# A first stage that takes over the targets and the weight scaling, split semaphores for small loads, and a score drain that starts three rounds early

### What is the reference?

```python
h = jnp.maximum(_layernorm(x, axis=-1), 0.0)
# graph layer (W, attn): adj is 2048 x 2048, h is 2048 x 256
h = h @ W;  s1 = h @ a1;  s2 = h @ a2
e = leaky_relu(s1[:, None] + s2[None, :], 0.2)
e = where(adj > 0, e, -9e15)
x = x + elu(softmax(e, axis=1) @ h)
h = jnp.maximum(_layernorm(x, axis=-1), 0.0)
# attention layer: targets h_target (2048 x 256), sources h
hs = layer_norm(h, ln1);  ht = layer_norm(h_target, ln1)
q = (ht @ Wq + bq) / sqrt(32);  k = hs @ Wk + bk;  v = hs @ Wv + bv     # 8 heads of 32
probs = softmax(where(adj != 0, q k^T, -1e30))
ht = layer_norm(ht + (probs v) @ Wo + bo, ln2)
x = x + ht + gelu(ht @ W1) @ W2
```

### Which lines change?

`small_in` is split by purpose, the small loads are put into another order, and the first adjacency tile is loaded behind those of the targets and the key and value weights. The high parts of the scaled key and value weights are made by ScalarE (`W_high`) and the low parts by VectorE (`W_low`); GpSimd no longer makes either. The target statistics, their turning and the query projection stand in the first stage and ahead of the graph loop. The first edge mask stands between two pairs of the first stage. ScalarE makes the exponential of a joined tile before its linear part. Three score rounds instead of two stand in the last steps of the graph loop, from the step of the last tile but one on, and four rounds lead the third stage instead of five.

```diff
@@ -73,8 +73,8 @@
 
 QUAD = 4
 ROUNDS = UNITS
-LEAD_ROUNDS = 5
-EARLY_ROUNDS = 2
+LEAD_ROUNDS = 4
+EARLY_ROUNDS = 3
 
 
 def build(nc, x, adj, nodemask, W0, attn0, h_target, ln1_scale, ln1_bias, Wq, bq, Wk, bk, Wv, bv, Wo, bo,
...
@@ -264,30 +265,44 @@
                 after(sp, E_step, (t - X_SLOTS) * POST + 1)
                 sp.dma_start(x_tile[:, t % X_SLOTS, :], x[t * P:(t + 1) * P, :]).then_inc(x_loaded[t % X_SLOTS], 16)
 
+            def load_row(dst, v, arrived):
+                sp.dma_start(dst[:], v.rearrange("(a d) -> a d", a=1).broadcast_to([P, D])).then_inc(arrived, 16)
+
+            def load_col(dst, v, arrived):
+                with nc.allow_non_contiguous_dma(reason="a few thousand single values, once"):
+                    sp.dma_start(dst[:], v.rearrange("(c p) -> p c", p=P)).then_inc(arrived, 16)
+
+            def load_weight(dst, w, arrived):
+                sp.dma_start(dst[:, :, 0:D], w.rearrange("(c p) n -> p c n", p=P)).then_inc(arrived, 16)
+
             xv = x.rearrange("(g t p) d -> g p t d", p=P, t=XG)
-            for g in range(2):
+            def load_group(g):
                 sp.dma_start(x_in_rows[:, XG * g:XG * (g + 1), :], xv[g]).then_inc(x_in[g], 16)
-            sp.dma_start(w0[:, :, 0:D], W0.rearrange("(c p) n -> p c n", p=P)).then_inc(w0_in, 16)
+
+            load_group(0)
+            load_weight(w0, W0, w0_in)
             for i in range(2):
                 sp.dma_start(att[:, i, :], attn0[i * D:(i + 1) * D, :].rearrange("d o -> o d").broadcast_to([P, D])).then_inc(w0_in, 16)
-            for g in range(2, NT // XG):
-                sp.dma_start(x_in_rows[:, XG * g:XG * (g + 1), :], xv[g]).then_inc(x_in[g], 16)
+            for g in range(1, NT // XG):
+                load_group(g)
+            sp.dma_start(target_rows[:], h_target.rearrange("(t p) d -> p t d", p=P)).then_inc(target_in, 16)
+            load_row(ln1s, ln1_scale, target_in)
+            load_row(ln1b, ln1_bias, target_in)
+            load_col(node_i, nodemask, node_in)
+            sp.dma_start(node_rows_i[0:2, :], nodemask.rearrange("(a n) -> a n", a=1).broadcast_to([2, N])).then_inc(node_in, 16)
+            load_col(ln1s_col, ln1_scale, key_value_in)
+            load_col(ln1b_col, ln1_bias, key_value_in)
+            load_weight(wk, Wk, key_value_in)
+            load_weight(wv, Wv, key_value_in)
             load_adj(0)
-            for dst, w in ((wk, Wk), (wv, Wv), (wq, Wq)):
-                sp.dma_start(dst[:], w.rearrange("(c p) n -> p c n", p=P)).then_inc(small_in, 16)
-            for dst, v in ((ln1s, ln1_scale), (ln1b, ln1_bias), (bvr, bv), (bkr, bk)):
-                if dst is bkr:
-                    sp.wait_ge(A_proj, PAIRS)
-                sp.dma_start(dst[:], v.rearrange("(a d) -> a d", a=1).broadcast_to([P, D])).then_inc(small_in, 16)
-                if dst is ln1b:
-                    sp.dma_start(node_rows_i[0:2, :], nodemask.rearrange("(a n) -> a n", a=1).broadcast_to([2, N])).then_inc(small_in, 16)
-                    sp.dma_start(target_rows[:], h_target.rearrange("(t p) d -> p t d", p=P)).then_inc(small_in, 16)
-                    with nc.allow_non_contiguous_dma(reason="a few thousand single values, once"):
-                        for col, whole_v in ((bq_col, bq), (ln1s_col, ln1_scale), (ln1b_col, ln1_bias), (node_i, nodemask)):
-                            sp.dma_start(col[:], whole_v.rearrange("(c p) -> p c", p=P)).then_inc(small_in, 16)
-                    load_adj(1)
-                    for t in range(X_SLOTS):
-                        load_x(t)
+            load_col(bq_col, bq, query_in)
+            load_weight(wq, Wq, query_in)
+            load_row(bvr, bv, query_in)
+            load_adj(1)
+            for t in range(X_SLOTS):
+                load_x(t)
+            sp.wait_ge(A_proj, PAIRS)
+            load_row(bkr, bk, bias_in)
             for t in range(2, NT):
                 load_adj(t)
                 if t > X_SLOTS:
@@ -324,15 +339,8 @@
                 pool.wait_ge(A_var, g + 1)
                 pool.tensor_tensor(rstd[:, at], mv[:, at, 1:2].rearrange("p k o -> p (k o)"), minus_half[:, 0:XG], ALU.pow).then_inc(A_root, 1)
 
-            pool.wait_ge(small_in, SMALL)
+            pool.wait_ge(node_in, 32)
             pool.tensor_scalar(node[:], node_i[:], 1, None, ALU.is_equal).then_inc(node_made, 1)
-            pool.tensor_scalar(bq_col[:], bq_col[:], -QSCALE, None, ALU.mult).then_inc(bq_scaled, 1)
-            pool.wait_ge(nodes_made, 2)
-            pool.tensor_scalar(nodes[0:2, :], node_rows_i[0:2, :], 1, None, ALU.is_equal).then_inc(nodes_made, 1)
-            for i, (w, scaled) in enumerate(((wk, straight), (wv, bent))):
-                for c in range(KC):
-                    pool.tensor_scalar(scaled[:, c, :], w[:, c, :], ln1s_col[:, c:c + 1], None, ALU.mult).then_inc(weights_scaled, 1)
-
             def queries():
                 pool.wait_ge(Q_var, 1)
                 pool.tensor_tensor(trstd[:], tmv[:, :, 1:2].rearrange("p k o -> p (k o)"), minus_half[:, 0:TT], ALU.pow).then_inc(Q_root, 1)
@@ -345,17 +353,10 @@
                 pool.wait_ge(Q_affine, 2)
                 pool.tensor_tensor(targets[:], target_rows[:], node[:, 0:TT].rearrange("p (t o) -> p t o", o=1).broadcast_to(wide), ALU.mult).then_inc(Q_affine, 1)
 
-            def key_value_weights():
-
-                pool.wait_ge(weights_scaled, 2 * KC)
-                for i, (scaled, part_a, part_b) in enumerate(((straight, wk_a, wk_b), (bent, wv_a, wv_b))):
-                    pool.tensor_scalar(part_a[:], scaled[:], 1.0, None, ALU.mult).then_inc(weight_parts_made, 1)
-                    pool.wait_ge(weight_parts_made, 2 * i + 1)
-                    pool.tensor_tensor(part_b[:], scaled[:], part_a[:].bitcast(F32), ALU.subtract).then_inc(weight_parts_made, 1)
-
             def biases():
 
                 pool.wait_ge(W_copied, 1)
+                pool.wait_ge(bias_in, 16)
                 pool.tensor_scalar(turned_a[:], joined[:], 1.0, None, ALU.mult).then_inc(bias_made, 1)
                 pool.tensor_scalar(bk_a[:], bkr[:], 1.0, None, ALU.mult).then_inc(bias_made, 1)
                 pool.wait_ge(bias_made, 2)
@@ -374,8 +375,11 @@
                             done += 1
                             pool.wait_ge(bias_made, done)
 
-            key_value_weights()
             queries()
+            pool.wait_ge(query_in, 48)
+            pool.tensor_scalar(bq_col[:], bq_col[:], -QSCALE, None, ALU.mult).then_inc(bq_scaled, 1)
+            pool.wait_ge(nodes_made, 2)
+            pool.tensor_scalar(nodes[0:2, :], node_rows_i[0:2, :], 1, None, ALU.is_equal).then_inc(nodes_made, 1)
             biases()
             pool.wait_ge(A_normed, NT)
             pool.wait_ge(A_proj, PAIRS)
...
@@ -461,7 +465,7 @@
 
             def turn_biases():
 
-                pe.wait_ge(small_in, SMALL)
+                pe.wait_ge(key_value_in, 64)
                 pe.wait_ge(A_hT, PAIRS)
                 for i, w in enumerate((wk, wv)):
                     for c in range(KC):
@@ -479,6 +483,7 @@
             def project_queries():
                 pe.wait_ge(Q_copied, 1)
                 pe.wait_ge(W_copied, 1)
+                pe.wait_ge(query_in, 48)
                 for m in range(KC):
                     for c in range(KC):
                         last = pe.matmul(pt[:, 0, m * ROWS:(m + 1) * ROWS], wq[:, c, m * P:(m + 1) * P], targetT[:, c, :], start=(c == 0), stop=(c == KC - 1))
@@ -530,7 +535,8 @@
                     pe.wait_ge(E_rows_a, t + 1)
                     pe.wait_ge(E_rows_b, t + 1)
                     if t == 0:
-                        pe.wait_ge(weight_parts_made, PREPARED)
+                        pe.wait_ge(W_high, 2 * KC)
+                        pe.wait_ge(W_low, 2 * KC)
                         pe.wait_ge(nodes_made, 3)
                         pe.wait_ge(bias_made, BIASED)
                         pe.wait_ge(Q_copied, 1)
@@ -594,7 +600,7 @@
                 if u == 0 and c == 0:
                     pe.wait_ge(values_ready, 2)
                     pe.wait_ge(E_value, NT)
-                    pe.wait_ge(E_bent, NT)
+                    pe.wait_ge(E_straight, NT)
                 if c == 0:
                     after(pe, C_unscaled, u - 1)
                 wait_copied(pe, u, c)
@@ -616,6 +622,8 @@
                 if g >= 2:
                     spread_group(g - 2)
             turn_biases()
+            turn_targets()
+            project_queries()
 
             for s in B_STEPS:
                 turn_weights(s, 0)
@@ -624,11 +632,8 @@
                 turn_weights(s, 1)
                 weigh(s, 0)
                 project_rows(s - 2)
-                if s == -1:
-                    turn_targets()
-                    project_queries()
-                if s >= NT:
-                    score_round(s - NT)
+                if s >= NT - 1:
+                    score_round(s - (NT - 1))
 
             for n in C_STEPS:
                 turn_probs(n - 1, 1)
...
```

(83 more changed lines are left out.)

### What did one profiled run look like?

One profiled execution on the slowest core, in us unless ns is written; L12 is line 12 of the kernel. 1 busy time (PEld: TensorE's weight loads), 2 busy tenths in 40 slices (PEclk: granted clock), 3 DMA queues, 4 the chain that ended last, 5 costly groups with the idle time before them and its releaser, 6 DMA issues.

```text
span 381.4 us, 6750 instructions; the slowest of 8 cores (375.9 to 381.4 us)
## 1 busy us (share of the span) xinstructions
PE 309.6 (81%) x2592; PEld 273.2 (72%) x2592; DVE 256.9 (67%) x555; ACT 200.4 (53%) x310; POOL 94.4 (25%) x101
## 2 busy tenths in 40 slices
PE   0299500189899999999999999774699999999977
PEld 0189400178899999999999999651277777788766
DVE  2773682619988889999888765425677777843463
ACT  1134330058777777777777773210456676677240
POOL 5220498995000000000000000211991000000020
PEclk9999955579999999999999999955589999999989
DMA  6964033203363333333320000006000000000000
GB/s 147 267 135 156 15 110 110 110 0 126 135 184 115 123 124 125 124 113 94 103 82 15 2 0 3 0 0 222 0 2 0 3 3 2 2 2 3 0 0 29
DMA packets 14163, 26.54 MB, mean 70 GB/s; under 512 B 3762, under 2 KB 11826, under 8 KB 12082
## 3 DMA queue, kind: packets, MB, share of 16 engines
q1 hardware_dynamic: 14132, 26.11, 21.7%
HBM read 25.85 MB, written 0.26 MB: 68 GB/s over the span
## 4 chain that ended last, share of the span: by engine, by line
PE 76%; POOL 8%; DVE 6%; DMA 4%; issue 3%; ACT 2%; SPq 1%; DVEq 0%; POOLq 0%
PE pa L513 23%; PE pt L429 10%; PE pa L603 8%; PE pq L429 7%; PE pt L546 6%; PE pq L590 6%; PE pq L450 4%; DMA x_in_rows<-in_x 3%; PE pt L552 3%; PE pt L678 2%; DVE ring L953 2%; POOL straight L334 2%; PE pa L687 2%; PE pa L575 1%; POOL nodes L331 1%
## 5 line engine op out<-in xcount | busy, mean ns | idle before, releaser
L513 PE MATMUL pa<-proj_a,weight_a 128*128 128x256 f32 x256 | 75.0, 293 | 1.3 <-issue 1.3
L513 PE MATMUL pa<-proj_b,weight_a 128*128 128x256 f32 x256 | 72.3, 282 | 0.0
L513 PE MATMUL pa<-proj_a,weight_b 128*128 128x256 f32 x256 | 72.3, 282 | 0.0
L885 DVE TENSOR_TENSOR weight_b<-pq,weight_a 128x1024 fp32r<-128x1024 f32 x32 | 39.1, 1223 | 16.4 <-ACT weight_a L724 16.4
L513 PEld LDWEIGHTS pa<-proj_a,weight_a 128*128 128x128 f32 x256 | 48.9, 191 | 1.5 <-issue 1.5
L513 PEld LDWEIGHTS pa<-proj_b,weight_a 128*128 128x128 f32 x256 | 49.0, 191 | 0.0
L513 PEld LDWEIGHTS pa<-proj_a,weight_b 128*128 128x128 f32 x256 | 48.9, 191 | 0.0
L387 POOL TENSOR_TENSOR brstd<-own_var,minus_half 128x1 f32<-128x1 f32 x16 | 8.8, 551 | 142.5 <-DVE own_var L914 142.5
L953 DVE CUSTOM_DVE_ANT_0 ring<-pq,mask,least 128x512 f32<-128x512 f32 x48 | 33.2, 747 | 15.9 <-PE pq L590 15.9
L790 ACT ACTIVATE ring<-ring,least 128x1024 f32<-128x1024 f32 x32 | 37.0, 1159 | 12.1 <-DVE least L953 12.1
L876 DVE CUSTOM_DVE_ANT_0 edge<-s_row,edge_mask 128x2048 f32<-128x2048 f32 x16 | 37.8, 2363 | 0.3 <-DVE mask L866 0.2
(11 more groups left out here) (166 smaller groups left out, 592.9 us busy)
## 6 DMA issues: line engine op xcount, KB each, us to landing
adj_in<-in_adj SPq DMA_DIRECT2D x16, 1024.0 KB, 4.9
x_in_rows<-in_x SPq DMA_DIRECT2D x4, 512.0 KB, 10.1
x_tile<-in_x SPq DMA_DIRECT2D x16, 128.0 KB, 2.1
w<-in_L_gnn_W SPq DMA_DIRECT2D x2, 1024.0 KB, 7.6
w<-in_L_gnn_W SPq DMA_DIRECT2D x1, 256.0 KB, 8.0
att<-in_L_gnn_attn SPq DMA_DIRECT2D x2, 128.0 KB, 9.4
wk<-in_L_gnn_Wk SPq DMA_DIRECT2D x1, 256.0 KB
wv<-in_L_gnn_Wv SPq DMA_DIRECT2D x1, 256.0 KB
```

What stands on the lines that cost most here:

```text
L513: last = pe.matmul(pa[:, t % 2, 0:D], weights[:, h, k * P:(k + 1) * P], rows[:, j, :], start=(j == 0 and i == 0), stop=(j == NT - 1 and i ...
L885: dve.tensor_tensor(weight_b[:, h, :], pq[:, h, :], weight_a[:, h, :].bitcast(F32), ALU.subtract).then_inc(B_b, 1)
```

### How long did it take before?

| | before |
|---|---|
| time, median of 3 runs | 383.95 us (381.24 to 383.96) |
| the profiled execution's own time | 383.18 us |
| span of its slowest core | 381.4 us |
| TensorE matmul busy | 309.6 us (81%) |
| VectorE busy | 256.9 us (67%) |
| ScalarE busy | 200.4 us (53%) |
| GpSimd busy | 94.4 us (25%) |
| TensorE busy from 40 to 60 us, and from 60 to 71 us | 3.58 us, 0.00 us |
| TensorE busy from 229 to 262 us, and from 262 to 275 us | 25.32 us, 6.42 us |
| granted TensorE clock in these four stretches | 0.69, 0.50, 0.80, 0.50 |

### Faster or slower?

Run time went down by 4.2%.

The kernel after takes 367.02 us as the median of 4 runs (366.31 to 367.53), against 383.94 us; the ratio is 0.958, with a 95% interval of 0.953 to 0.962. It is 16.9 us faster, where 40 us were forecast, and lies above the range.

The account below looks back on a forecast made before the run. The prediction took TensorE's waits for other engines as the limit where the change acts. It summed 25 us ahead of the graph loop and 15 us behind it to 40 us saved: 344 us, range 336 to 354.

Parts of the forecast that it names:

- both mechanisms: Ahead of the graph loop, GpSimd's chain leaves TensorE's path; behind it, fewer score rounds wait for VectorE: 25 and 15 us.
- the front: Up to the first weighing: scaling and target work leave the path, weighing starts near 61 us, 25 us gained after a ramp.
- the drain and the third stage: Score rounds before the steady part: some 16 us saved, less about 1 us for one more steady round, 15 us.
- an estimated 5 us: First stage: added to the score row's 42.2 us because VectorE copies pairs out before the next statistics.
- The point the gain was counted from: First weighing before the change, taken as 88.32 us; expected near 61 us after, 27 us earlier.
- From the whole row to the first weighing: VectorE's masks, edge masks, low key and value weights and first low weights, from 47 us on: about 14 us.
- the ramp: At the first weighing: may take 2 us of the 27 us by which it starts earlier, leaving 25 us.
- The number of pitches saved in the drain: Score rounds 4.93 us apart, each waiting for VectorE; about three such pitches go, some 16 us.
- The cost in the third stage: Steady part: one more score round runs there, for about 1 us.
- The way to a slower kernel: 16 graph steps each grow 3 us through ScalarE's swapped linear passes: 48 us against 40, near 392 us; slower 0.02.

### Why was the prediction wrong?

The direction and both mechanisms were right, both sizes were too large: 25 us were forecast for the front (all that lies ahead of the graph loop) and 9.3 us came (at the second half of the second tile's weighing), 15 us for the drain and the third stage and 7.6 us came.

- **The main cause: what the first stage loses.** The forecast named the right mechanism (VectorE copies pairs out before the next statistics) and put an estimated 5 us on it, without a working. The score row came 14.8 us later: it was whole at 57.04 us instead of 42.20 us. With the statistics of the third and fourth group of x and the normalising of the third put back ahead of the first copies, and the target work kept ahead of the last normalising, the row was whole at 47.89 us and the kernel took 355.6 us instead of 367.0 us. In the kernel after, each group pays the whole round from copy over statistics, GpSimd's root and normalising to the first turn, and TensorE stands still meanwhile: its waits for the normalising rose from 5.4 to 16.3 us. It then comes back at a lower granted clock (0.83 on the mean of the stretch, against 1.00 before). From 44.60 to 48.00 us it was 0.51, the lower of the two levels (1.2 GHz), and the two pair projections of the third group took 5.26 us there, where the same 16 instructions took 3.65 us before:

```profile
44.60:48.00 3.40, 3.40 (x10) 2.71 (x9) 0.00 (x0) 0.60 (x1) 3.40 (x1) 0.51 0.00 0
```
```profile
44.65 5.26 PE L454 MATMUL pq<-w,hT 128*128 128x258 f32 x16
```
```profile
31.77 3.65 PE L450 MATMUL pq<-w,hT 128*128 128x258 f32 x16
```

  With the target work also moved behind the last normalising, the row was whole at 41.33 us, so order and target work together account for the whole delay. Against that run, the way from the turning of the second group to the whole row took 40.74 us instead of 24.50 us: 11.6 us of the growth are idle time of TensorE, and 4.6 us longer busy time of the same 124 matmuls.
- **Target work in the first stage.** The forecast set no price on it. Moving it behind the last normalising was worth nothing in the order of the kernel after (367.1 us), where the row came 1.5 us earlier and the loss behind it ate that up; with the order put right it was worth 2.6 us (353.0 against 355.6 us).
- **The point the gain was counted from.** The forecast took 88.32 us as the first weighing. That is the first one that the chain of waits lists, the second half of the first tile; the first weighing itself starts at 83.56 us, in a row of the timeline of the kernel before:

```profile
83.56 0.36 PE L513 MATMUL pa<-proj_a,weight_a 128*128 128x256 f32 x1 [1.28 <-issue]
```

  This made the gain 4.8 us too large. From the whole row to the first weighing 14 us were forecast and 15.8 us measured, and the ramp took 1.5 us (10.8 us earlier at the first weighing, 9.3 us at the second tile's second half) where 2 us were forecast: these two terms were close.
- **The number of pitches saved in the drain.** Three rounds early and one round less in the lead were taken for three pitches (times from one score round to the next) of 4.93 us, and the forecast wrote 16 us for them, though three make 14.8 us. Before, only one of the two early rounds was hidden; the second already waited for the last projection, at 255.10 us. After, two are hidden and the third waits in the same way, at 245.45 us. So two pitches go: with the drain of the kernel before put back it takes 26.03 us from the last projection to the steady part, in the kernel after 16.88 us, 9.15 us less. With that drain the kernel took 374.6 us, 7.6 us more, where three pitches would have made it 14 to 15 us.
- **The cost in the third stage** was forecast as 1 us and came to 1.9 us: from the start of the steady part to the end of the last weighing of values it takes 76.75 us (to 339.08 us) instead of 74.81 us (to 356.00 us). One round more is 1.07 us. The other 0.9 us is a step in which VectorE finishes the first context right behind the last round (from the last round to the third value product behind it 6.21 us, 315.70 to 321.91 us, and before 5.33 us, 329.22 to 334.55 us); in the timeline of the kernel after, the copy that TensorE's next half turn waits for starts only at 320.51 us:

```profile
319.48 0.20 DVE L982 RECIPROCAL recip<-unscaled 128x8 f32<-128x8 f32 x1
...
320.51 0.68 DVE L976 COPY probs<-pt 128x512 f32<-128x512 f32 x1
```

- **The way to a slower kernel**, that the swapped order of ScalarE's two passes on a joined tile lengthens the graph steps, didn't come about: thirteen steps take 131.40 us (weighings of the same half at 92.57 and 223.97 us), and before 131.39 us (101.88 and 233.27 us).

### What carries over to other kernels?

Work that is moved off a long wait into an earlier stage is free only if it doesn't stand between a producer and the engine that sets that stage: before adding work to an in-order engine, follow one whole round from its result back to the next input of the busy engine, not the engine's own busy time. Count a saving in a software pipeline from the rounds that are hidden, not from the rounds that are moved. And read a first event from the timeline, since a chain of waits lists only what was on the chain.

### What did the runs show of the hardware that was not expected?

Elementwise work of GpSimd can stretch short work of VectorE several times over. The four normalisings of a group take 1.38 us alone; in the kernel after, beside three GpSimd operations on the targets, they took 4.13 us:

```profile
39.98 4.13 DVE L847 TENSOR_SCALAR normed<-x_in_rows,mv,rstd 128x256 f32<-128x256 f32 x4
40.21 1.30 POOL L352 TENSOR_TENSOR target_rows<-target_rows,ln1s 128x512 f32<-128x512 f32 x1 [0.92 <-DVE target_rows L955]
41.59 1.26 POOL L352 TENSOR_TENSOR target_rows<-target_rows,ln1b 128x512 f32<-128x512 f32 x1
42.93 1.04 POOL L354 TENSOR_TENSOR targets<-target_rows,node 128x512 f32<-128x512 f32 x1
```

The growth is 2.75 us, and the three GpSimd operations last 3.60 us; with the target work moved behind them the same four took 1.38 us. Likewise, VectorE's two low key weights took 1.29 us in the kernel after and 4.26 us in the kernel with the target work moved behind the last normalising, where GpSimd's node rows (5.46 us) fell beside them: one of the two took 3.86 us, the other 0.48 us. It isn't so for all work. The two low value weights that followed there, by the profile still beside the node rows, took 0.47 us each, and a pair copy, which reads PSUM and one tile of SBUF, took 0.69 us beside the node rows of the kernel after, as it does elsewhere:

```profile
44.37 5.37 POOL L382 TENSOR_SCALAR nodes<-node_rows_i 2x2048 fp32r<-2x2048 int32 x1
...
49.02 0.69 DVE L864 TENSOR_TENSOR proj_b<-pq,proj_a 128x512 fp32r<-128x512 f32 x1 [0.65 <-ACT proj_a L700]
```

The Trainium skill says in "GPSIMD Engine Reference", section "Key points", that GpSimd shares its SBUF interfaces with VectorE and that the contention is with VectorE instructions in a 2-port mode or with two SBUF inputs. The stretched low key weight, with two SBUF inputs, and the pair copy, with one, agree with it; no trace shows whether the normalisings ran in a 2-port mode, and why the low value weights weren't stretched stays open.
